# A recommendation kernel (CIN and MLP): the second field set's transposes and block-diagonal copies moved ahead of the first set's pair products

## The diff under test

From tile 2 on, VectorE waits for W's gathers and transposes W into `xe` right behind A's transpose into `xe`, and makes its two copies of W into `bd` before A's pairs; these copies now read `xe` and not `own`. The transposes into `own` stay with each set's pairs. Tiles 0 and 1 keep W behind A's pairs. At the start a row `empty_bd` with zeros and ones is made by VectorE, and ScalarE writes it into both `bd` buffers, into the second one only behind the fills of tile 0; the clear and the memsets of ones on VectorE, and the clear of the second buffer ahead of everything, are gone.

```diff
-            nc.vector.memset(zero[:], 0.0).then_inc(zero_ready, 1)
+            nc.vector.memset(empty_bd[:], 0.0).then_inc(empty_cleared, 1)
             nc.vector.memset(pairs[:, :, ONE:ONE + 1], 1.0)
-            nc.vector.memset(bd[0][:], 0.0).then_inc(cleared_vec, 1)
+            dve.wait_ge(empty_cleared, 1)
+            for g in range(NG):
+                last = nc.vector.memset(empty_bd[K * g:K * g + K, ONE_SLOT, g:g + 1], 1.0)
+            last.then_inc(empty_ready, 1)
...
-            dve.wait_ge(cleared_vec, 1)
-            set_ones(0)
...
-            dve.wait_ge(bd_cleared, 1)
-            set_ones(1)
...
             def transpose_set(x, t, par):
-                dve.wait_ge(gathered[par][x], (t + (2 - par)) * (8 * FETCHED[x]))
-                if x == 0:
-                    dve.wait_ge(picked, t + 1)
-                    dve.wait_ge(bd_ready, t)
-                    dve.wait_ge(pairs_ready[1], t)
-                else:
-                    dve.wait_ge(pairs_ready[0], t + 1)
...
-                if x == 1 and not first:
-                    for g in range(BD_BY_SCALAR, NG):
-                        last = nc.vector.tensor_copy(bd_part(par, 1, g), own_fields(1)[K * g:K * g + K])
-                    last.then_inc(bd_by_vector, 1)
...
+                nc.vector.transpose(view(xe, XE0[x], [(1, SETS[x]), (XE, NS)]), blocks_of(x, par)).then_inc(xe_ready[x], 1)
+
+            def transpose_own(x, t, par):
+                nc.vector.transpose(view(own, 0, [(1, SETS[x]), (SETS[x], NS)]), blocks_of(x, par)).then_inc(own_ready, 1)
...
+            def fill_block_diagonal(t, par):
+                dve.wait_ge(xe_ready[1], t + 1)
+                dve.wait_ge(bd_cleared, 2)
+                for g in range(BD_BY_SCALAR, NG):
+                    last = nc.vector.tensor_copy(bd_part(par, 1, g), xe_part(1, g))
+                last.then_inc(bd_by_vector, 1)
...
             def form_pairs(x, t, par, last=False):
-                transpose_set(x, t, par)
+                first = isinstance(t, int) and t < 2
+                if x == 0:
+                    gathers_landed(0, t, par)
+                    dve.wait_ge(picked, t + 1)
+                    dve.wait_ge(bd_ready, t)
+                    dve.wait_ge(pairs_ready[1], t)
+                    transpose_set(0, t, par)
+                else:
+                    dve.wait_ge(pairs_ready[0], t + 1)
+                if first == (x == 1):
+                    gathers_landed(1, t, par)
+                    transpose_set(1, t, par)
+                transpose_own(x, t, par)
+                if first == (x == 1) and not (first and t == 0):
+                    fill_block_diagonal(t, par)
...
+            def clear_block_diagonal(par):
+                copy(bd[par][:].rearrange("p s j g -> p s (j g)"),
+                     view(empty_bd, 0, [(0, NS), (1, NJ * NG)])).then_inc(bd_cleared, 1)
...
-            act.wait_ge(zero_ready, 1)
-            copy(bd[1][:].rearrange("p s j g -> p (s j g)"), zero[:].broadcast_to([P, NS * NJ * NG])).then_inc(bd_cleared, 1)
+            act.wait_ge(empty_ready, 1)
+            clear_block_diagonal(0)
...
-            act.wait_ge(ones_set, 2 * NG)
+            act.wait_ge(bd_cleared, 1)
             fill_block_diagonal(0, 0, 0)
             fill_block_diagonal(1, 0, 0)
+            clear_block_diagonal(1)
+            act.wait_ge(bd_cleared, 2)
```

More of the change, by code:

```diff
@@ L243, in dlrm_kernel @@
         b2k = sb("b2k", [P, 1])
-        zero = sb("zero", [P, 1])
+        empty_bd = sb("empty_bd", [P, NJ, NG])
         row_ids = sb("row_ids", [P, CHUNKS], I32)
@@ L284, in dlrm_kernel @@
         ident_ready = sem("ident_ready")
-        cleared_vec = sem("cleared_vec")
-        ones_set = sem("ones_set")
+        empty_cleared, empty_ready = sem("empty_cleared"), sem("empty_ready")
         ids_ready = [sem(f"ids_ready{i}") for i in range(2)]
@@ L297, in dlrm_kernel @@
         picked = sem("picked")
-        zero_ready, bd_cleared = sem("zero_ready"), sem("bd_cleared")
+        bd_cleared = sem("bd_cleared")
         w1_folded = sem("w1_folded")
@@ L471, in _ @@
                 copy_ids(t, t)
-            def set_ones(par):
-                for g in range(NG):
-                    nc.vector.memset(bd[par][K * g:K * g + K, :, ONE_SLOT, g], 1.0).then_inc(ones_set, 1)
-            dve.wait_ge(cleared_vec, 1)
-            set_ones(0)
             def split_tables():
@@ L539, in _, with blocks_of, gathers_landed @@
             choose(0)
+            def blocks_of(x, par):
+                return emb[par][:, K * FIRST[x]:K * (FIRST[x] + SETS[x])].rearrange("p (f k) -> p f k", k=K)
+            def gathers_landed(x, t, par):
+                dve.wait_ge(gathered[par][x], (t + (2 - par)) * (8 * FETCHED[x]))
             def transpose_set(x, t, par):
-                dve.wait_ge(gathered[par][x], (t + (2 - par)) * (8 * FETCHED[x]))
-                if x == 0:
-                    dve.wait_ge(picked, t + 1)
-                    dve.wait_ge(bd_ready, t)
-                    dve.wait_ge(pairs_ready[1], t)
-                else:
-                    dve.wait_ge(pairs_ready[0], t + 1)
[L552 to L559, removed]
-                if x == 1 and not first:
-                    for g in range(BD_BY_SCALAR, NG):
-                        last = nc.vector.tensor_copy(bd_part(par, 1, g), own_fields(1)[K * g:K * g + K])
-                    last.then_inc(bd_by_vector, 1)
-                turned = src[:, K * (N1 - WRAP):K * (N1 + WRAP)].rearrange("p (b f k) -> p b f k", b=2, k=K)
+                nc.vector.transpose(view(xe, XE0[x], [(1, SETS[x]), (XE, NS)]), blocks_of(x, par)).then_inc(xe_ready[x], 1)
+            def transpose_own(x, t, par):
+                nc.vector.transpose(view(own, 0, [(1, SETS[x]), (SETS[x], NS)]), blocks_of(x, par)).then_inc(own_ready, 1)
+                turned = emb[par][:, K * (FIRST[x] + N1 - WRAP):K * (FIRST[x] + N1 + WRAP)].rearrange(
+                    "p (b f k) -> p b f k", b=2, k=K)
                 for i, to in enumerate((XE0[x] - WRAP, XE0[x] + NA)):
@@ L569, in transpose_set @@
                 last.then_inc(wrapped[x], 1)
+                dve.wait_ge(own_ready, 2 * t + (x + 1))
                 dve.wait_ge(xe_ready[x], t + 1)
                 dve.wait_ge(wrapped[x], t + 1)
+            def fill_block_diagonal(t, par):
[4 more added lines that the diff above has]
+                last.then_inc(bd_by_vector, 1)
             def products_of(x, r, rows, own0, own_steps, xe0, xe_steps):
```

## The program it belongs to

```python
e = jnp.stack([tbl_f[ids[:, f]] for f in range(26)], axis=1)      # (1024, 26, 32)

def _cin_layer(x_prev, x0, W, b):
    return jnp.einsum('bik,bjk,hij->bhk', x_prev, x0, W) + b[None, :, None]
x1 = _cin_layer(e, e, W1, b1)                                    # H1 = 128
x2 = _cin_layer(x1, e, W2, b2)                                   # H2 = 128
z = jnp.sum(jnp.concatenate([x1, x2], axis=1), axis=-1)          # (1024, 256)
h = jnp.concatenate([z, dense_ctx], axis=1)
h = jnp.maximum(h @ W_top1 + b_top1, 0.0)
h = jnp.maximum(h @ W_top2 + b_top2, 0.0)
y = h @ W_top3
```

## The kernel as it stood

| | |
|---|---|
| time, median of 3 runs | 266.04 us (265.53 to 268.8) |
| the profiled execution | 265.31 us, its span 263.3 us |
| TensorE busy | 234.1 us (89%) |
| VectorE, ScalarE, GpSimd busy | 172.3, 157.5, 169.6 us |
| TensorE waited for VectorE's copies into `bd` (L563) | 3.4 us in 5 waits, the longest 1.1 us |
| TensorE waited ahead of the first tile's products | 10.0 us |
| VectorE waited for gathers ahead of `xe` (L554) | 2.3 us in 5 waits, the longest 0.9 us |
| VectorE's clear of one `bd` buffer at the start | from 1.61 us, 2.94 us long |
| VectorE's first copy of ids | at 4.48 us; the ids' DMA was issued at 0.74 us and landed in 3.4 us |
| GpSimd's first gather | at 5.57 us, after 4.00 us of waiting for the copy of ids |

### One profiled run, no edit

One profiled execution on the slowest core, in us unless ns is written; L12 is line 12 of the kernel. 1 busy time (PEld: TensorE's weight loads), 2 busy tenths in 40 slices (PEclk: granted clock), 3 DMA queues, 4 the chain that ended last, 5 costly groups with the idle time before them and its releaser, 6 DMA issues. The chain is left out here.

```text
span 263.3 us, 6079 instructions
## 1 busy us (share of the span) xinstructions
PE 234.1 (89%) x2277; PEld 220.1 (84%) x2277; DVE 172.3 (65%) x392; ACT 157.5 (60%) x293; POOL 169.6 (64%) x175
## 2 busy tenths in 40 slices
PE   0799608977999999998999999989999999999986
PEld 0456308976999899998999899979998999899985
DVE  7976989999890789078906991599259915950000
ACT  5366873739657465747674766476647664766313
POOL 2787777787777777777777777777777777100000
PEclk9999965999999999999999999999999999999999
DMA  7942100213312330233123312321332123002200
GB/s 255 358 170 59 15 12 14 48 36 61 67 24 59 71 67 15 68 68 71 12 68 66 68 14 67 66 67 15 68 65 63 18 67 62 18 2 54 55 8 1
DMA packets 16337, 16.21 MB, mean 62 GB/s; under 512 B 5577, under 2 KB 13801, under 8 KB 16194
## 3 DMA queue, kind: packets, MB, share of 16 engines
q1 hardware_dynamic: 9746, 11.82, 16.1%
q0 software_dynamic: 5376, 2.76, 8.0%
q10 hardware_dynamic: 1200, 1.43, 1.6%
HBM read 10.03 MB, written 0.00 MB: 38 GB/s over the span
## 5 line engine op out<-in xcount | busy, mean ns | idle before, releaser
L445 POOL DMA_INDIRECT emb<-in_tbl,ids_now x168 | 168.8, 1005 | 54.9 <-issue 50.9
L865 PE MATMUL ring<-bd,pairs 128*91 128x108 f32 (+1 forms) x1024 | 100.1, 260 | 13.3 <-issue 10.0
L865 PEld LDWEIGHTS ring<-bd,pairs 128*91 128x91 f32 (+1 forms) x1024 | 98.0, 168 | 14.9 <-issue 14.8
L722 ACT ACTIVATE prod<-ring 91x432 f32<-91x432 f32 (+1 forms) x128 | 67.4, 529 | 30.3 <-PE ring L865 29.8
L576 DVE TENSOR_TENSOR pairs<-own,xe 128x896 f32<-128x896 f32 (+1 forms) x64 | 54.1, 913 | 0.3
L722 ACT ACTIVATE bd<-xe 32x416 f32<-32x416 f32 x50 | 48.3, 966 | 9.5 <-DVE xe L554 7.9
L879 PE MATMUL z_ps<-prod,vt 128*128 128x128 f32 x416 | 49.7, 277 | 1.9 <-DMA extra_sb<-prod 1.1
L879 PEld LDWEIGHTS z_ps<-prod,vt 128*128 128x128 f32 x416 | 47.6, 192 | 3.8 <-issue 2.2
L509 DVE TENSOR_REDUCE emb<-h_ps 128x160 f32<-128x480 f32 x8 | 5.2, 656 | 51.1 <-PE h_ps L904 43.2
L501 DVE TENSOR_SCALAR chosen<-ids_across,row_of 125x640 bf16<-125x640 int32 x64 | 31.7, 566 | 0.0
L1027 PE MATMUL ring<-w1s,w2t 128*128 128x365 f32 x52 | 19.8, 539 | 8.9 <-DVE w1s L530 8.4
(11 more groups left out here) (68 smaller groups left out, 158.3 us busy)
## 6 DMA issues: line engine op xcount, KB each, us to landing
emb<-in_tbl,ids_now POOLq DMA_INDIRECT x168
ids_across<-in_picked_ids SPq DMA_DIRECT2D x8, 320.0 KB, 3.7
extra_sb<-prod SPq DMA_DIRECT2D x24, 78.0 KB
prod<-prod SPq DMA_DIRECT2D x8, 175.5 KB
w2t<-in_L_rec_W SPq DMA_DIRECT2D x1, 1216.0 KB, 10.5
cross_sb<-prod SPq DMA_DIRECT2D x72, 6.5 KB
prod<-prod SPq DMA_DIRECT2D x8, 143.0 KB
wt_sb<-in_W_top SPq DMA_DIRECT2D x2, 512.0 KB, 12.6
```

Of the source, the lines that this page charges most:

```text
L445: pool.indirect_dma_start(out=emb[par][:, K * f:K * f + K], out_offset=None, in_=tables[f][:, :], in_offset=bass.IndirectOffsetOnAxis(ap=i ...
L722: return nc.scalar.activation(dst, src, ACT.Copy)
L865: mm = pe.matmul(tile_bank(t, m)[0:ROWS[x], u * NJ * NG:(u + 1) * NJ * NG], pairs[:, s, ROW0[x]:ROW0[x] + ROWS[x]], bd[par][:, s].rearrang ...
```

## A guess before measuring

It took W's gathers, issued by GpSimd at 26.57 us a tile, to bound the kernel. The last tile starts 4.2 us later, the gathers begin about 0.3 us earlier, net about 3.9 us later: 269.9 us, range 268.6 to 271.3.

## On the chip

The kernel now needs 1.5% more time.

With the change the kernel took 270.97 us (median of 4 runs, 269.99 to 271.25), the kernel before 266.54 us in the same comparison (265.53 to 268.8): ratio 1.0148, 95% interval 1.0076 to 1.022, so slower by about 4 us. The profiled execution took 271.13 us with a span of 269.0 us, 5.7 us above the span of before; the medians differ by 4.4 us.

The account below looks back on a forecast made before the run.

Parts of the forecast that it names:

- The step that carried the sum: From tile 2 on: A's pairs fall behind W's landing; GpSimd's 26.57 us a tile stays, so lateness neither grows nor shrinks.
- W's landing in the last tile: Last tile: W's gathers land at 226.67 us, 2.39 us behind GpSimd's last issue at 224.28 us.
- The last tile's start: TensorE in the last tile: starts at 234.8 us in place of 230.54 us, 4.2 us later.
- The chain behind the landing: VectorE, W's transpose to the end of A's pairs: 7.9 us; TensorE starts at landing plus 8.1 us.
- The copies into the block-diagonal operand: VectorE's copies of W, within the work behind W's landing: 1.86 us.
- The start: Kernel start: VectorE loses its 2.94 us clear, but the gathers begin only about 0.3 us earlier.
- A premise: Kernel before, from tile 2 on: a tile's start is tied to W's gathers, which GpSimd issues without a break.
- ScalarE's late clear of the second buffer: ScalarE in tile 0: the clear falls there and is hidden behind tile 2's wait.

## Afterwards

### Why the prediction of about 4 us more was right, and where its terms were not

**The main cause.** The kernel got slower because VectorE now stops for the gathers of W, the second set of fields, with the pairs of A, the first set, still to be formed. A's pairs used to be made while the last gathers of a tile were still under way; with the change TensorE starts the last tile 7.2 us behind the begin of W's transpose, before 3.5 us. The new order alone, on the old start, cost that, and the last tile's start moved by 3.8 us: 269.68 us against 266.16 us, ratio 1.0146 (interval 1.0113 to 1.0179); the whole change had 1.0148 (1.0076 to 1.022). And where W came early, because four of its thirteen gathers were left out from tile 2 on, the same new order was faster than the old: 261.89 us against 266.97 us. So it isn't the order in itself, but the order together with gathers that land last.

**The step that carried the sum held.** The prediction set A's pairs behind W's landing and took GpSimd's pace of 26.6 us a tile as fixed, so that the lateness of one tile is paid once at the end and not in each tile. The profile after the change shows a pace of 26.6 us, and the last tile's start is late by what the span is late, 5.7 us; tile 2's start was 6.1 us late already. In tiles 3 and 4 W had even landed when VectorE came to it, and TensorE didn't wait; from tile 5 on the gathers were last again. Tile 2 lost 1.7 us more to a lower clock (its first products took 7.82 us in place of 6.16 us), and this left no trace at the end: the last tile again waited 0.75 us for A's pairs.

**That the number came so close is in part luck.** The forecast of 269.9 us lies 1.1 us under the measured 270.97 us, but two of its terms were off, in opposite directions. W's landing in the last tile was put at 226.67 us; with the change W's transpose began at 229.04 us, 2.4 us later: 1.9 us by the later last gather, 0.5 us by a longer landing (2.90 us behind the start of that gather, where tile 2 of before had shown 2.39 us). The chain behind it was put 0.9 us too long. The last tile's start, put at 234.8 us by these two terms, was at 236.24 us.

**The chain behind the landing was put too long**, 8.1 us up to TensorE's start, and measured 7.2 to 7.5 us in the four tiles from tile 2 on in which VectorE waited for W. The copies into the block-diagonal operand were taken at their old 1.86 us; reading the SBUF tile in place of the PSUM one, the two took 1.14 us in tile 2 (0.59 us each in the mean of all, before 0.92 us). The Trainium skill (VectorE: DVE Perf Modes, Why PSUM operands drop a tier) says that an operand in PSUM shuts out the mode that uses both SBUF read ports. The direction, 0.92 to 0.59 us, agrees with that, but another copy of 416 values a partition out of the same PSUM tile, into `pairs`, took 0.59 us too; so the source alone doesn't explain the difference, and no run here shows the mode itself.

**The start was taken as 0.3 us of gain and is a loss.** With the new start alone, under the old order, the kernel took 267.78 us (ratio 1.0077, 1.0039 to 1.0114). GpSimd does begin 0.3 us earlier (5.27 us, before 5.57 us), but its last gather of tile 0 starts at 34.9 us in both profiles with the new start, at 33.0 to 34.4 us in four profiles with the old one. The timeline of the kernel with the change shows where time goes, VectorE's subtractions and casts beside GpSimd's gathers (first the small tables, behind the dots the dense part):

```profile
8.26 1.49 DVE L482 TENSOR_TENSOR prod<-prod,small 125x1280 f32<-125x1280 f32 x1
8.65 2.08 POOL L444 DMA_INDIRECT emb<-in_tbl,ids_now  x1 [0.30 <-issue]
9.78 0.83 DVE L484 CAST small<-prod 125x1280 bf16<-125x1280 f32 x1
...
31.34 1.22 DVE L457 TENSOR_TENSOR dense_t<-prod,dense_t 64x1024 fp32r<-64x1024 f32 x1
31.83 1.55 POOL L444 DMA_INDIRECT emb<-in_tbl,ids_now  x1 [0.30 <-issue]
```

The first gather takes 2.08 us in place of 0.94 us and ends at 10.73 us, 0.12 us behind the end of the cast (10.61 us). Beside the two other casts a gather takes 1.67 and 2.09 us and ends as close behind the cast; 3.0 us over the usual length in sum. In the kernel before, whose casts come 1.6 us later, three gathers take 1.17, 1.39 and 2.08 us, 1.8 us over the usual length:

```profile
10.95 1.39 POOL L445 DMA_INDIRECT emb<-in_tbl,ids_now  x1 [0.30 <-issue]
11.40 0.83 DVE L490 CAST small<-prod 125x1280 bf16<-125x1280 f32 x1
...
12.65 2.08 POOL L445 DMA_INDIRECT emb<-in_tbl,ids_now  x1 [0.30 <-issue]
13.79 0.83 DVE L494 CAST small<-prod 125x1280 bf16<-125x1280 f32 x1
```

The casts can't be the whole cause: at 0.94 us the gather from 8.65 us would have ended at 9.59 us, ahead of the cast, and what ran over its start was the subtraction; and the gather at 31.83 us was held beside a subtraction that no cast follows. Which of the two holds how much is open. That moving this work moved the gathers was read from the traces, not tried by itself; some gathers later in the first two tiles were held as well, with either start.

**Whether the two parts add.** By the medians the new order alone cost 3.5 us and the new start alone 1.6 us, the whole change 4.4 us; the difference lies within the intervals. In the profile of the start alone tile 1 starts 3.6 us late, by the gathers and by a clock that fell to 0.78 on the end of tile 0, and under the old order 2.5 us of this are left at the last tile. Under the new order tile 2 waits for A's pairs in any case (2.33 us), so that the later gathers should count and not the clock; that is argued from the profiles and not shown. Beside the new order alone the whole change took 1.3 us more in the median (270.97 against 269.68 us).

**A premise was wrong, without harm.** The prediction said that in the kernel before a tile's start is tied to W's gathers from tile 2 on. The trace of the kernel before shows that for tiles 2 to 4 only, with waits of 0.34, 0.32 and 0.16 us for the DMA ahead of W's transpose; in tiles 5 to 7 the transpose follows A's pairs without one. With four of the gathers left out the old order took 266.97 us, no less, and still 26.5 us a tile: VectorE's chain from the picked rows through A's pairs and W's copies set the pace. The gathers took nearly as long, which is why a change of that chain ran at once into them. ScalarE's late clear of the second buffer was hidden, as foreseen: it ran 3.09 us ahead of the first evictions, and tile 0's products took 13.64 us (before 14.36 us).

### What to carry to other kernels

Before work is moved ahead of other work on an in-order engine, look at when its input lands: a wait in front takes all that stands behind it along, and work that was done during the transfer falls behind its end. Where two chains have nearly the same pace (here 26.5 and 26.6 us a tile), shortening one shows nothing but the other; cutting the other for a look, as with the four gathers, tells what the change would be worth once it is shortened as well. A start that is freed on one engine moves its later instructions against those of another, so compare the durations there and not only the first start.

### What was not expected of the hardware

- A gather of GpSimd that ran beside a subtraction and then a cast of VectorE, both from SBUF to SBUF, took up to 2.09 us in place of 0.94 us, and ended 0.11 to 0.12 us behind the cast. Beside a subtraction alone one took 1.55 us.
- A copy of 32 x 416 f32 into the block-diagonal operand took 0.59 us from SBUF and 0.92 us from PSUM; a copy of 128 x 416 f32 from PSUM into `pairs` took 0.59 us.
- Behind TensorE's wait of 2.33 us (3.60 us with the order alone) the first products of tile 2 took 7.82 us in place of 6.16 us. The window of the order alone gives the granted clock:

```profile
101.20:109.00 7.80, 7.77 (x65) 7.78 (x66) 7.55 (x15) 3.71 (x7) 5.99 (x6) 0.78 0.11 15
```

  A mean of 0.78 lies between the two levels of 1.2 and 2.4 GHz (0.5 and 1.0); the stretch from 111.0 us on is back at 1.00. A wait of 1.93 or 1.94 us stands near 60 us in all six profiles, and only in the two with the new start were tile 0's products behind it at 0.77 or 0.78, in the others at 1.00. The length of one wait doesn't tell whether the clock falls.
